# A four-layer graph network: attention run head by head instead of two heads at a time

## The chip, the cores and the metric

One core of a Trainium2 chip runs the kernel. Its engines are TensorE (PE, with weight loads PEld), VectorE (DVE), ScalarE (ACT), GpSimd (POOL) and SyncE (SP). The metric is the device time of one execution in microseconds (us), as the median of several runs.

## The reference

Eight graphs of 1024 nodes with 128 features; `adj` is a 0/1 matrix of 1024 x 1024 for each. Four residual layers follow one another, each behind a layer norm and (but for the last) a ReLU.

```python
h = jnp.maximum(_layernorm(x, axis=-1), 0.0)
x = x + _L0_gnn_ref(adj, h, W, b)        # max over the first 25 neighbours, then a dense layer
h = jnp.maximum(_layernorm(x, axis=-1), 0.0)
x = x + _L1_gnn_ref(h, adj, W, a)        # e = relu(s_i + t_j), masked softmax, att @ (h W), elu
h = jnp.maximum(_layernorm(x, axis=-1), 0.0)
x = x + _L2_gnn_ref(h, adj, W, a)        # the same with a leaky relu, no elu
h = jnp.maximum(_layernorm(x, axis=-1), 0.0)
x = x + _L3_gnn_ref(h, adj, Wq, bq, Wk, bk, Wv, bv, Wo, bo)
# the last one: 8 heads of D = 16
scores = jnp.einsum('bhnd,bhmd->bhnm', q, k) / math.sqrt(D)
scores = jnp.where(adjacency[:, None] == 0, -jnp.inf, scores)
out = jnp.einsum('bhnm,bhmd->bhnd', jax.nn.softmax(scores, axis=-1), v)
out = out.transpose(0, 2, 1, 3).reshape(b, n, e) @ Wo.T + bo
```

## The kernel before

The whole program is written out by hand: each engine has its own sequence of instructions (`stages` for each engine), and semaphores join them. A sequence runs in program order, so where a piece of work is written sets when it can run.

The graphs run one after another. Beside graph g the gathering layer of the next graph (called a, `beside`) is worked off in small pieces, and beside that the keys and neighbour lists of the one after (called n, `ahead`). For the gathering layer DVE makes lists of the 25 nearest neighbours (`lists`, in pieces; `list_piece` picks eight more at a time), POOL gathers 25 rows for each of 8 tiles by indirect transfers (line 462) into one of two buffers, and DVE folds the rows to their maximum (`fold_rows` in three parts, `reduce_rows` for all three). A buffer is free for the next gather but one when its fold is done.

The two additive layers each begin with row maxima (`add_max`, line 764), then a row of column maxima (`add_row`, line 788), then 8 tiles of logits (`add_logits`, line 800, over two pairs of PSUM banks filled by the bias matmuls of lines 1612 and 1614), an exponential on ACT and the weighing matmuls (line 1578).

The heads (`attend`) are worked off in four groups of two. A softmax needs its row's maximum first. For the two heads of the first group, `first_scores` (line 1651) computes all scores once alone and DVE takes the maxima over full rows of 1024 (line 879, which includes adding the mask). For later groups, `next_scores` (line 1665) computes score halves of 512 into two PSUM banks beside the current group's work, one at each slot of a step, and DVE takes their maxima (line 887). The maxima are rounded in three terms (lines 894 to 902) and moved under the queries (`max_rows`), so that the scores proper (line 1689) already have them subtracted; line 1691 adds the mask. ACT exponentiates each tile of 1024 columns (line 1235). TensorE then makes the sums over the keys (line 1702), four matmuls side by side in column tiles: two heads by two halves of the queries. Steps alternate between the two heads of the group. At the end `project` transposes the sums, DVE divides by the denominators (`normalise`), and `out_project` applies the last matrix.

ACT also makes the next graph's mask `mb` (line 1127) out of the integer matrix, one tile at a time, from two buffers that it refills itself (`load_mask`, line 1136); a mask tile can be overwritten when the last head's maxima have used it. `apply_first` (line 1064) normalises the next graph's input tiles of the first additive layer.

## Time and profile before

| | |
|---|---|
| median of 3 runs | 2749.56 us (2739.7 to 2752.41) |
| the profiled execution | 2753.43 us |
| its span, first to last instruction | 2751.3 us |
| mean granted TensorE clock | 0.869 of full speed |
| busy PE / DVE / ACT / POOL | 2036.8 / 1997.8 / 1219.0 / 1572.7 us |
| busy shares | 74% / 73% / 44% / 57% |

The profile is of one execution. The busy shares are means over stages in which different engines set the pace, so they do not say by themselves what an edit is worth; the rows below are taken stage by stage from the second graph (graph 1).

### The profile page before, as it was taken

How to read it: one execution, taken by the hardware profiler on the slowest of the kernel's cores; microseconds unless marked ns; L12 is line 12 of the kernel's file. 1: busy time of each engine (PE TensorE's matmuls, PEld its weight loads, DVE VectorE, ACT ScalarE, POOL GpSimd, SP SyncE). 2: the span in 40 equal slices, each digit the busy share in tenths (PEclk: the TensorE clock that was granted, in tenths of full speed). 3: DMA queues.
4: the chain of work that ended last, by engine and by line, in shares of the span. 5: the costliest groups of instructions: out<-in, count | busy, mean ns of one | idle time of the engine just before them, and what ended most of it. 6: DMA issues, size and time to landing. Idle time of an engine off the chain costs nothing.

```text
span 2751.3 us, 40534 instructions
## 1 busy us (share of the span) xinstructions
PE 2036.8 (74%) x11756; PEld 994.2 (36%) x11756; DVE 1997.8 (73%) x6135; ACT 1219.0 (44%) x1489; POOL 1572.7 (57%) x1608
## 2 busy tenths in 40 slices
PE   2111446798769877897769877998789886987698
PEld 1000234233533354234523354325523452335322
DVE  8433537888888877887788878887888867745663
ACT  3200313267326743465326733475336722572254
POOL 4777777675757576667657576657667576200000
PEclk9999867699869987798869977898779987997699
DMA  5556436744575446734574456634673457210100
GB/s 159 120 67 57 81 59 72 109 79 101 71 99 82 108 71 92 90 107 75 68 101 73 107 70 100 91 107 73 68 112 68 84 50 98 22 47 8 30 19 8
DMA packets 122220, 213.56 MB, mean 78 GB/s; under 512 B 41795, under 2 KB 67525, under 8 KB 121989
## 3 DMA queue, kind: packets, MB, share of 16 engines
q0 software_dynamic: 51200, 104.96, 35.9%
q1 hardware_dynamic: 60036, 70.77, 8.2%
q10 hardware_dynamic: 10752, 35.13, 4.0%
q8 instruction: 98, 1.61, 0.2%
q14 instruction: 134, 1.09, 0.1%
HBM read 176.75 MB, written 8.39 MB: 67 GB/s over the span
## 4 chain that ended last, share of the span: by engine, by line
PE 52%; DVE 14%; issue 12%; POOL 9%; ACT 8%; DMA 2%; ACTq 1%; DVEq 0%; SPq 0%; POOLq 0%
POOL rows L462 9%; PE ps L1702 8%; PE ps L1578 8%; PE ps L1689 7%; PE ps L1665 7%; PE ps L1691 7%; PE ps L1612 3%; ACT U L1235 3%; DVE U L879 3%; PE ps L1614 2%; PE ps L1651 2%; DVE parts L764 1%; PE ps L1527 1%; ACT U L1221 1%; PE ps L1517 1%
## 5 line engine op out<-in xcount | busy, mean ns | idle before, releaser
L462 POOL DMA_INDIRECT rows<-hscr,idx x1600 | 1571.6, 982 | 783.8 <-issue 618.6
L1235 ACT ACTIVATE U<-ps 128x1024 f32<-128x1024 f32 x512 | 521.5, 1023 | 351.0 <-PE ps L1691 338.4
L887 DVE CUSTOM_DVE_ANT_0 junk<-ps,mb 128x512 bf16<-128x512 f32 x768 | 511.6, 692 | 142.7 <-PE ps L1665 135.3
L1689 PE MATMUL ps<-U 99*128 99x512 bf16 x1024 | 398.4, 389 | 18.0 <-ACT U L1221 15.8
L1691 PE MATMUL ps<-mT,identbig 128*128 128x512 fp8e4 x1024 | 396.9, 388 | 0.0
L1665 PE MATMUL ps<-U 96*128 96x512 bf16 x768 | 300.1, 393 | 12.8 <-DVE mxp L887 4.7
L1702 PE MATMUL ps<-U,vaug 128*17 128x512 f32 x2048 | 270.1, 598 | 38.9 <-ACT U L1235 38.2
L1578 PEld LDWEIGHTS ps<-haug,U 128*128 128x128 f32 x2048 | 279.9, 212 | 3.7
L1578 PE MATMUL ps<-haug,U 128*128 128x131 f32 x2048 | 281.0, 297 | 0.0
L800 DVE SCALAR_TENSOR_TENSOR U<-U,dcs,ps 128x1024 f32<-128x1024 f32 x128 | 163.4, 1278 | 128.8 <-PE ps L1614 90.3
L675 DVE TENSOR_TENSOR rows<-rows 128x1536 f32<-128x1536 f32 x64 | 112.1, 1752 | 152.7 <-DMA rows<-hscr,idx 152.7
L1651 PE MATMUL ps<-U 96*128 96x512 bf16 x256 | 129.7, 623 | 79.4 <-DMA U<-parts 55.2
L1665 PEld LDWEIGHTS ps<-U 96*128 96x128 bf16 x768 | 74.9, 98 | 287.6 <-DVE mxp L887 228.5
L764 DVE CUSTOM_DVE_ANT_0 parts<-ps,mb 128x1024 bf16<-128x1024 f32 x128 | 149.1, 1221 | 40.3 <-PE ps L1527 28.5
L879 DVE CUSTOM_DVE_ANT_0 U<-ps,mb 128x1024 bf16<-128x1024 f32 x128 | 151.7, 1223 | 33.4 <-PE ps L1651 28.8
L1689 PEld LDWEIGHTS ps<-U 99*128 99x128 bf16 x1024 | 101.0, 99 | 198.1 <-issue 83.3
L1463 PE MATMUL ps<-ident,agg 128*128 128x128 f32 x64 | 21.0, 328 | 202.4 <-DVE xA L699 174.2
L1221 ACT ACTIVATE U<-ps 3x1024 bf16<-3x1024 bf16 x64 | 64.7, 1012 | 210.0 <-PE ps L1674 208.7
L1179 ACT ACTIVATE U<-U,dcs 128x1024 f32<-128x1024 f32 x64 | 73.5, 1148 | 169.3 <-DVE U L800 169.2
L1517 PE MATMUL ps<-ident,outT 128*128 128x128 f32 x192 | 41.9, 382 | 136.5 <-DVE outT L742 133.3
L1179 ACT ACTIVATE U<-U 128x1024 f32<-128x1024 f32 x64 | 67.6, 1056 | 169.2 <-DVE U L800 169.2
L1691 PEld LDWEIGHTS ps<-mT,identbig 128*128 128x128 bf16 x1024 | 101.8, 99 | 92.1 <-issue 6.7
(192 smaller groups left out, 2881.4 us busy)
## 6 DMA issues: line engine op xcount, KB each, us to landing
adjk<-in_adj SPq DMA_DIRECT2D x64, 512.0 KB
adjm<-in_adj ACTq DMA_DIRECT2D x64, 512.0 KB, 3.7
rows<-hscr,idx POOLq DMA_INDIRECT x1600
U<-parts SPq DMA_DIRECT2D x720, 32.0 KB
x<-in_x SPq DMA_DIRECT2D x8, 512.0 KB, 4.3
hscr<-hA SPq DMA_DIRECT2D x8, 512.0 KB
out_x<-U SPq DMA_DIRECT2D x8, 512.0 KB, 3.3
U<-parts ACTq DMA_DIRECT2D x48, 32.0 KB
```

The source lines that it names most:

```text
L462: pool.indirect_dma_start(out=rows[:, t % 2, k * C:(k + 1) * C], out_offset=None, in_=hscr[par][:, :], in_offset=bass.IndirectOffsetOnAxis ...
L764: V.tensor_tensor_reduce(out=junk_add[:, t % 2, :], in0=banks(MXB), in1=mb[:, t, :], scale=1.0, scalar=-HUGE, op0=ALU.add, op1=ALU.max, ac ...
L800: V.scalar_tensor_tensor(out=Z[:, jt % 2, :], in0=NS, scalar=dcs[:, 0, jt:jt + 1], in1=banks(zbank(l, jt)), op0=ALU.max, op1=ALU.add).then ...
L879: V.tensor_tensor_reduce(out=junk_first[:, v % 2, :], in0=banks(2 * (v % 2)), in1=mb[:, t, :], scale=1.0, scalar=-HUGE, op0=ALU.add, op1=A ...
L887: V.tensor_tensor_reduce(out=junk[:, n * HALF:(n + 1) * HALF], in0=ps[:, MXB + n, :], in1=mb[:, t, n * HALF:(n + 1) * HALF], scale=1.0, sc ...
L1235: A.activation(PT3[:, n % 2, 2 * m:2 * m + 2, :], ps[:, 2 * m:2 * m + 2, :], ACT.Exp).then_inc(p_ready.sem, 1)
L1578: last = M(o, PT[:, jt, t * P:(t + 1) * P], haug[:, jt, :], start=(l == 0 and jt == 0 and t == t0), stop=(jt == T - 1 and t == t1 - 1))
L1651: last = M(ps[:, 2 * (v % 2) + n, :], stackq[0:KQ, h, t * P:(t + 1) * P], stackk[0:KQ, h, n * HALF:(n + 1) * HALF], start=True, stop=True)
L1665: M(ps[:, MXB + n, :], stackq[0:KQ, h, t * P:(t + 1) * P], stackk[0:KQ, h, n * HALF:(n + 1) * HALF], start=True, stop=True).then_inc(mx_fu ...
L1689: M(o, stackk[0:KS, h, k * P:(k + 1) * P], stackq[0:KS, h, ih * HALF:(ih + 1) * HALF], start=True, stop=False)
L1691: last = M(o, identbig[:, :], mT[:, k, ih * HALF:(ih + 1) * HALF], start=False, stop=True)
L1702: last = M(ps[32 * c:32 * c + VW, OUTB, :], vaug[:, k, grp * GH + c // 2, :], PT3[:, n % 2, c, :], start=(k == 0), stop=(k == T - 1), tile ...
```

## The change

The heads are run one at a time, eight tiles each. Only head 0's maxima are made alone; every other head's come from score halves beside the head ahead of it, three slots to a tile, in the first 16 slots. A tile's scores alternate between two pairs of banks, and four exponentiated tiles are held instead of two steps. Sums are made for two tiles of one head at once (the four column tiles are two tiles by two halves of the queries), so each half of a tile's keys has a partial sum; `merge_head` multiplies the sums with a matrix of zeros and ones that adds the two partial sums and transposes in one matmul. Heads 0 to 5 are merged beside head 7. The normalisation has three parts.

Round about, side work is placed anew. On ACT all eight masks of the next graph and the transfers that refill their buffers stand in the last two heads, and the normalised tiles ahead of the last exponentials. On DVE the folds and keys stand behind the odd heads, the list pieces are split further; those of the fourth list move from the end of the heads into the additive layers, and the fold of tile 1 ends behind the second and third logits of layer 0.

```diff
-MX0 = GH * T
-MXN = MX0 + (H - GH) * T * 2
+MX0 = T
+MXN = MX0 + (H - 1) * T * 2
...
-SLOTS = 5
+SLOTS = 3
+HELD = 4
+HPB = 3
+OW = T // 2 * 2 * VW
...
+            V.tensor_tensor(merge[:, 0:VW], ident[:, 0:VW], ident[:, 64:64 + VW], ALU.add)
+            V.tensor_tensor(merge[:, VW:2 * VW], ident[:, 32:32 + VW], ident[:, 96:96 + VW], ALU.add)
...
                     elif jt == 1:
                         if is_first(g):
                             beside(fold_rows, 1, 0)
-                        ahead(stats_A, par)
+                        beside(fold_rows, 1, 1)
                     elif jt == 2:
-                        if is_first(g):
-                            beside(fold_rows, 1, 1)
-                        else:
-                            beside(lists, 3, 1 - par, ROUNDS + 2, ROUNDS + 4)
+                        beside(fold_rows, 1, 2)
                         beside(finish_rows, 0, 1 - par)
                     elif jt == 3:
-                        if is_first(g):
-                            beside(fold_rows, 1, 2)
-                        else:
-                            beside(lists, 3, 1 - par, ROUNDS + 4)
-                        ahead(scales_A)
+                        ahead(stats_A, par)
                     elif jt == 4:
                         beside(fold_rows, 2, 0)
                     elif jt == 5:
-                        beside(fold_rows, 2, 1)
+                        ahead(scales_A)
                     elif jt == 6:
                         ahead(make_key, 0, ABANK)
+                        beside(fold_rows, 2, 1)
                     else:
                         beside(fold_rows, 2, 2)
+                        if not_first(g):
+                            beside(lists, 3, 1 - par, 0, 2)
 
                 def beside_second(jt):
-                    if jt == 1:
+                    if jt == 0:
+                        if not_first(g):
+                            beside(lists, 3, 1 - par, ROUNDS + 2, ROUNDS + 4)
+                    elif jt == 1:
+                        if not_first(g):
+                            beside(lists, 3, 1 - par, ROUNDS + 4)
                         beside(finish_rows, 2, 1 - par)
-                    if jt == 5:
+                    elif jt == 5:
                         ahead(make_key, 2, ABANK)
-                    ahead(list_piece, 0, par, jt)
+                    if jt in (2, 3, 4, 5, 6, 7):
+                        ahead(lists, 0, par, *((0, 1), (1, 2), (2, 4), (4, 5), (5, 6), (6, 8))[jt - 2])
...
                 add_row(g, 1)
+                if not_first(g):
+                    beside(lists, 3, 1 - par, 2, ROUNDS + 2)
                 add_logits(g, 1, beside_second)
...
                 ahead(lists, 1, par, 0, 2)
-                head_max(g, 0, lambda: None)
+                head_max(g, 0)
                 beside(finish_rows, 4, 1 - par)
                 beside(reduce_rows, 5)
-                head_max(g, 1, lambda: beside(finish_rows, 5, 1 - par))
+                head_max(g, 1)
+                beside(finish_rows, 5, 1 - par)
                 ahead(lists, 1, par, 2, 4)
+                head_max(g, 2)
                 ahead(make_key, 4, ABANK)
                 beside(reduce_rows, 6)
-                head_max(g, 2, lambda: beside(finish_rows, 6, 1 - par))
+                head_max(g, 3)
+                beside(finish_rows, 6, 1 - par)
+                ahead(lists, 1, par, 4, 6)
+                head_max(g, 4)
                 ahead(make_key, 5, ABANK)
                 beside(reduce_rows, 7)
-                head_max(g, 3, lambda: beside(finish_rows, 7, 1 - par))
+                head_max(g, 5)
+                beside(finish_rows, 7, 1 - par)
+                ahead(lists, 1, par, 6)
+                head_max(g, 6)
                 ahead(make_key, 6, ABANK)
-                ahead(lists, 1, par, 4)
+                ahead(lists, 2, par, 0, 2)
+                head_max(g, 7)
+                ahead(make_key, 7, ABANK)
                 beside(mark_empties, 1 - par)
-                ahead(lists, 2, par)
+                beside(norm_rows_B, 0)
                 ahead(reduce_rows, 0)
-                ahead(make_key, 7, ABANK)
-                beside(norm_rows_B, 0)
-                ahead(lists, 3, par, 0, ROUNDS + 2)
-                normalise(g)
-                ahead(reduce_rows, 1)
+                ahead(lists, 2, par, 2, 7)
+                normalise(g, 0)
+                normalise(g, 1)
+                ahead(lists, 2, par, 7)
+                normalise(g, 2)
+                ahead(fold_rows, 1, 0)
...
+            def exps(g, h, beside_tile):
                 for k in range(T):
-                    n = grp * T + k
-                    for m in range(GH):
-                        act.wait_ge(st_full.sem, st_full.of(g, 2 * n + m + 1))
-                        if n >= 2 and m == 0:
-                            act.wait_ge(pv3_done.sem, pv3_done.of(g, n - 1))
-                        A.activation(PT3[:, n % 2, 2 * m:2 * m + 2, :], ps[:, 2 * m:2 * m + 2, :],
-                                     ACT.Exp).then_inc(p_ready.sem, 1)
-                        if k == 0 and m == 0 and grp > 0:
-                            out_copy(g, grp - 1)
-                        beside_half(2 * k + m)
+                    n = h * T + k
+                    act.wait_ge(st_full.sem, st_full.of(g, n + 1))
+                    if n >= HELD:
+                        act.wait_ge(pv3_done.sem, pv3_done.of(g, (n - HELD) // 2 + 1))
+                    A.activation(PT3[:, n % HELD, :, :], ps[:, 2 * (n % 2):2 * (n % 2) + 2, :], ACT.Exp).then_inc(p_ready.sem, 1)
+                    if k == 1 and h > 0:
+                        out_copy(g, h - 1)
+                    if k == T - 2 and h < H - 1:
+                        max_rows(g, h + 1)
+                    beside_tile(h % 2 * T + k)
...
+                def last_two(half):
                     if half == 0:
                         ahead(adj_bits, 7)
-                    if half == 6:
+                    if half == 4:
                         ahead(adj_T, 7, ABANK)
-                    if half == 14:
+                    if half in (2, 3, 5, 6, 7, 8, 9, 10):
+                        t = (2, 3, 5, 6, 7, 8, 9, 10).index(half)
+                        beside(mask, t)
+                        if t + 2 < T:
+                            beside(load_mask, t + 2)
+                    if half == 12:
                         beside(empties_row)
-                    if half in (1, 3, 5, 7, 9):
-                        beside(mask, (half - 1) // 2 + 3)
-                    if half in (0, 2, 4, 6):
-                        beside(load_mask, half // 2 + 4)
-
-                exps(g, 3, masks)
-                out_copy(g, 3)
-                beside(apply_first, 0)
+                    if half in (13, 14):
+                        beside(apply_first, half - 13)
+
+                exps(g, H - 2, last_two)
+                exps(g, H - 1, last_two)
+                beside(relu_T, 0)
+                out_copy(g, H - 1)
                 beside(mask_T, 0)
-                beside(apply_first, 1)
                 att_evac(g)
-                beside(relu_T, 0)
...
+            def pair_sums(g, p):
+
+                h = p // (T // 2)
+                pe.wait_ge(p_ready.sem, p_ready.of(g, 2 * p + 2))
+                if p % (T // 2) == 0 and h > 0:
+                    pe.wait_ge(out_evac.sem, out_evac.of(g, h))
+                for c in range(4):
+                    n = 2 * p + c // 2
+                    last = M(ps[32 * c:32 * c + VW, OUTB, :], vaug[:, n % T, h, :], PT3[:, n % HELD, c % 2, :],
+                             start=(p % (T // 2) == 0), stop=(p % (T // 2) == T // 2 - 1), tile_position=(0, 32 * c))
+                last.then_inc(pv3_done.sem, 1)
...
+            def attend(g, h, beside_slot):
+
+                for k in range(T):
+                    n = h * T + k
+                    if n >= 2:
+                        pe.wait_ge(p_ready.sem, p_ready.of(g, n - 1))
                     if k == 0:
                         pe.wait_ge(m3_ready.sem, m3_ready.of(g, h + 1))
                     for ih in range(2):
+                        o = ps[:, 2 * (n % 2) + ih, :]
                         M(o, stackk[0:KS, h, k * P:(k + 1) * P], stackq[0:KS, h, ih * HALF:(ih + 1) * HALF],
                           start=True, stop=False)
                         last = M(o, identbig[:, :], mT[:, k, ih * HALF:(ih + 1) * HALF], start=False, stop=True)
                         if ih == 1:
                             last.then_inc(st_full.sem, 1)
+                        beside_slot(SLOTS * k + ih)
+                    if k % 2 == 1 and n >= 3:
+                        pair_sums(g, (n - 3) // 2)
                     beside_slot(SLOTS * k + 2)
+                    if k == T - 2 and h < H - 1:
+                        max_rows(g, h + 1)
+
...
+            def merge_head(g, h):
+
+                pe.wait_ge(out_evac.sem, out_evac.of(g, h + 1))
+                bank, h0 = ((MXB, 0), (MXB + 1, 3), (0, 6))[h // HPB]
+                if h == 0:
+                    pe.wait_ge(m3_ready.sem, m3_ready.of(g, H))
+                elif h == 6:
+                    pe.wait_ge(p_ready.sem, p_ready.of(g, H * T - 1))
+                for t in range(T // 2):
+                    c = (h - h0) * OW + t * 2 * VW
+                    last = M(ps[:, bank, c:c + 2 * VW], sums_of(h)[:, t * P:(t + 1) * P], merge[:, :], start=True, stop=True)
...
+                def besides(h, slot):
+                    grp, at = h // 2, h % 2 * SLOTS * T + slot
+                    if h < H - 1 and slot < 2 * T:
+                        next_scores(g, h + 1, slot)
+                    if h == H - 1 and slot % SLOTS == 2 and slot // SLOTS < 6:
+                        merge_head(g, slot // SLOTS)
+                    if grp < NG - 1:
+                        if at == 14:
+                            beside(agg_T, 5 + grp, n, 4 + grp)
+                        if at == 20:
+                            beside(agg_out, 5 + grp)
+                        if at == 29:
+                            ahead(word_T_beside, 4 + grp, a, 6 + grp)
+                        if at == 41:
+                            ahead(words, 4 + grp, ABANK)
+                    else:
+                        if at == 10:
+                            ahead(word_T_beside, 7, a, T)
+                        if at == 20:
+                            ahead(words, 7, ABANK)
+                        if at == 31:
+                            beside(erow_T, n)
+
+                for h in range(H):
+                    attend(g, h, lambda slot: besides(h, slot))
+                merge_head(g, 6)
                 beside(trans_x, 0)
+                pair_sums(g, H * T // 2 - 1)
+                beside(add_rows, 0)
+                merge_head(g, 7)
+                beside(mask_T, 0)
                 beside(mask_T, 1)
+                transpose_heads(g)
```

On TensorE, in the heads, the names are: U the stacked queries, keys or exponentials, mT the transposed mask, ps PSUM. Before, inside a group of two heads:

```order
L1689 MATMUL ps<-U 128x512
L1691 MATMUL ps<-mT,identbig 128x512
L1665 MATMUL ps<-U 128x512
L1689 MATMUL ps<-U 128x512
L1691 MATMUL ps<-mT,identbig 128x512
L1665 MATMUL ps<-U 128x512
L1702 MATMUL ps<-U,vaug 17x512 x4
L1665 MATMUL ps<-U 128x512
L1689 MATMUL ps<-U 128x512
L1691 MATMUL ps<-mT,identbig 128x512
```

After, an even tile of a head (line 1672 is the score half for a maximum, 1705 and 1707 the scores and the mask; the register rows set a wait):

```order
L1705 MATMUL ps<-U 128x512
L1707 MATMUL ps<-mT,identbig 128x512
L1671 REGISTER_ALU
L1672 MATMUL ps<-U 128x512
L1705 MATMUL ps<-U 128x512
L1707 MATMUL ps<-mT,identbig 128x512
L1671 REGISTER_ALU
L1672 MATMUL ps<-U 128x512
L1671 REGISTER_ALU
L1672 MATMUL ps<-U 128x512
```

The score halves for maxima, which stood apart, now come one behind the other at the end of each even tile in the first 16 slots; the sums stand between the last two halves of the odd tiles.

On DVE, at the start of the second additive layer, before (c3row is the row of column maxima, line 800 the logits, line 597 a list piece):

```order
L783 TENSOR_TENSOR c<-csc,c 128x8
L788 COPY c3row<-ps 3x1024
L800 SCALAR_TENSOR_TENSOR U<-U,dcs,ps 128x1024
L597 MAX wtop<-key 128x8 x2
L600 ISA
L602 MATCH_REPLACE key<-wtop,key 128x256
L600 REGISTER_ALU
L602 MATCH_REPLACE key<-wtop,key 128x256
L800 SCALAR_TENSOR_TENSOR U<-U,dcs,ps 128x1024
```

After (the first logits, now line 811, come behind all list rows of the pieces 2 to 5; the register rows set waits):

```order
L794 TENSOR_TENSOR c<-csc,c 128x8
L799 COPY c3row<-ps 3x1024
L604 REGISTER_ALU
L608 MAX wtop<-key 128x8
L604 REGISTER_ALU
L608 MAX wtop<-key 128x8
L611 REGISTER_ALU
L613 MATCH_REPLACE key<-wtop,key 128x256
L611 REGISTER_ALU
L613 MATCH_REPLACE key<-wtop,key 128x256
```

The list pieces stand ahead of the first logits, where before only one piece stood behind them.

On ACT, at the end of the heads of the first graph, before (mb the mask, adjm its buffer, U the exponentials, line 1235):

```order
L1127 ACTIVATE mb<-adjm 128x1024
L1235 ACTIVATE U<-ps 128x1024
L1104 ACTIVATE adjT<-ps 128x1024
L1136 DMA adjm<-in_adj 128x1024
L1235 ACTIVATE U<-ps 128x1024
L1127 ACTIVATE mb<-adjm 128x1024
L1235 ACTIVATE U<-ps 128x1024
L1136 DMA adjm<-in_adj 128x1024
L1235 ACTIVATE U<-ps 128x1024
L1127 ACTIVATE mb<-adjm 128x1024
```

After (1256 the exponential, 1148 the mask, 1157 the issue of a transfer, 1125 the adjacency's transpose, 1241 the maxima's rows):

```order
L1256 ACTIVATE U<-ps 128x1024
L1148 ACTIVATE mb<-adjm 128x1024
L1157 DMA adjm<-in_adj 128x1024
L1256 ACTIVATE U<-ps 128x1024
L1241 ACTIVATE U<-ps 3x1024
L1148 ACTIVATE mb<-adjm 128x1024
L1157 DMA adjm<-in_adj 128x1024
L1256 ACTIVATE U<-ps 128x1024
L1148 ACTIVATE mb<-adjm 128x1024
L1157 DMA adjm<-in_adj 128x1024
```

A transfer's issue, which stood an exponential behind the mask that frees its buffer, now comes right behind that mask.

## Rows read from the trace of the kernel before

**Rows 1.** Windows of graph 1: stretch, length, busy time (instructions) of each engine, TensorE clock, DMA

```profile
822.50:858.00 35.50, 34.90 (x198) 11.76 (x198) 29.30 (x86) 20.38 (x21) 23.59 (x25) 0.92 0.71 102
858.00:891.80 33.80, 32.54 (x202) 11.21 (x199) 28.84 (x81) 21.02 (x24) 24.17 (x24) 1.00 0.36 68
...
926.80:954.80 28.00, 23.74 (x144) 7.04 (x144) 26.93 (x126) 25.16 (x27) 9.07 (x10) 1.00 0.39 116
...
1023.00:1053.00 30.00, 25.90 (x115) 17.27 (x115) 23.96 (x55) 10.51 (x18) 23.13 (x23) 0.67 0.61 67
```

**Rows 2.** DVE timeline: start, duration, line, operation, [idle before, releaser]

```profile
807.01 1.22 DVE L879 CUSTOM_DVE_ANT_0 U<-ps,mb 128x1024 bf16<-128x1024 f32 x1
...
817.61 1.22 DVE L879 CUSTOM_DVE_ANT_0 U<-ps,mb 128x1024 bf16<-128x1024 f32 x1
```

**Rows 3.** PE timeline where the second pair of heads gives way to the third

```profile
893.61 0.38 PE L1665 MATMUL ps<-U 96*128 96x512 bf16 x1
894.24 0.39 PE L1665 MATMUL ps<-U 96*128 96x512 bf16 x1 [0.25 <-DVE mxp L887]
894.46 0.38 PE L1689 MATMUL ps<-U 99*128 99x512 bf16 x1
```

**Rows 4.** DVE timeline at the end of the third pair of heads

```profile
917.63 0.69 DVE L887 CUSTOM_DVE_ANT_0 junk<-ps,mb 128x512 bf16<-128x512 f32 x1
...
918.29 0.69 DVE L887 CUSTOM_DVE_ANT_0 junk<-ps,mb 128x512 bf16<-128x512 f32 x1
...
919.95 0.20 DVE L902 TENSOR_TENSOR m<-mneg,m 128x16 bf16<-128x16 f32 x1
```

**Rows 5.** DVE timeline, side work for the next graphs during the heads

```profile
855.67 1.75 DVE L675 TENSOR_TENSOR rows<-rows 128x1536 f32<-128x1536 f32 x1
...
859.50 0.29 DVE L689 TENSOR_TENSOR agg<-rows 128x128 f32<-128x128 f32 x1
...
930.23 0.74 DVE L597 MAX8 wtop<-key 128x8 f32<-128x256 f32 x2
...
935.55 0.48 DVE L597 MAX8 vals<-key 128x8 f32<-128x128 f32 x2
```

**Rows 6.** ACT timeline: start of the program, start and end of the fourth pair

```profile
59.91 1.05 ACT L1127 ACTIVATE mb<-adjm 128x1024 bf16<-128x1024 int32 x1
...
61.42 1.06 ACT L1127 ACTIVATE mb<-adjm 128x1024 bf16<-128x1024 int32 x1 [0.46 <-ACT mb L1127]
...
928.88 0.59 ACT L1226 ACTIVATE outT<-ps 128x512 f32<-128x512 f32 x1
...
957.00 1.65 ACT L1064 ACTIVATE outT<-xA,lnB 128x128 f32<-128x128 f32 x4 [0.40 <-PE ps L1723]
```

**Rows 7.** PE timeline ahead of layer 0's logits

```profile
975.95 0.61 PE L1560 MATMUL ps<-identb,c 128*3 128x128 bf16 x8 [0.56 <-DVE c L783]
```

**Rows 8.** DVE and PE timelines, start of the second additive layer

```profile
1041.42 0.68 DVE L788 COPY c3row<-ps 3x1024 bf16<-3x1024 bf16 x1 [1.10 <-PE ps L1560]
...
1046.02 0.63 PE L1612 MATMUL ps<-c3row,onesb 3*128 3x512 bf16 x1
...
1048.06 3.70 PE L1578 MATMUL ps<-haug,U 128*128 128x131 f32 x16
...
1054.00 1.96 PE L1578 MATMUL ps<-haug,U 128*128 128x131 f32 x16
```

**Rows 9.** POOL and DVE timelines and one window of line 462, gathers and folds

```profile
418.40 0.95 POOL L462 DMA_INDIRECT rows<-hscr,idx  x1 [0.30 <-issue]
...
424.50 1.76 DVE L675 TENSOR_TENSOR rows<-rows 128x1536 f32<-128x1536 f32 x1 [6.13 <-DMA rows<-hscr,idx]
...
975.20:1007.80 32.60, 25.28 (x25) 0.79 0.56 99
...
988.31 1.26 DVE L800 SCALAR_TENSOR_TENSOR U<-U,dcs,ps 128x1024 f32<-128x1024 f32 x1
...
1028.98 1.23 DVE L764 CUSTOM_DVE_ANT_0 parts<-ps,mb 128x1024 bf16<-128x1024 f32 x1 [1.61 <-PE ps L1527]
```

More of the change, by code:

```diff
@@ L1323, in stages @@
-                max_rows(g, 2)
-                def late_masks(half):
-                    bits_heads(6, half)
-                    if half in (11, 13, 15):
-                        beside(mask, (half - 11) // 2)
-                    if half in (12, 14):
-                        beside(load_mask, (half - 12) // 2 + 2)
-                exps(g, 2, late_masks)
-                max_rows(g, 3)
-                def masks(half):
+                for h in range(0, H - 2):
+                    exps(g, h, lambda half: bits_heads(4 + h // 2, half))
```

272 lines of the change are left out of this document (101 added, 171 removed).

## The prediction

> **What bounds it.** I read the windows by stage first [rows 1], since the engine that limits changes from stage to stage; then, where two engines are nearly even, the timeline of each at the place where the other waits. All times are those of graph 1, whose period (one eighth of the work) is like that of the other middle graphs.
>
> In two of the windows the heads are bound by TensorE: the second pair of heads (858.00 to 891.80) takes 33.8 us with PE busy 32.54; the first pair takes 35.5 [rows 1]. In the fourth pair PE has only 23.74 of 28.0 and ACT 25.16: the exponentials and, between them, the masks of the next graph are the limit there [rows 1]. Ahead of the heads the first pair's maxima are made alone, and DVE sets the pace: a full-width maximum takes 1.22, the eighth begins at 807.01, the sixteenth at 817.61 [rows 2]. In the additive layers the chain runs by turns over PE and DVE, and PE ran at a granted clock of 0.67 from 1023 to 1053 [rows 1].
>
> **Part a.** One head less alone. The eight maxima of the second head leave the entrance: 817.61 - 807.01 = 10.6 [rows 2]. They come back as 16 half-wide ones beside head 0's scores, so the price is in part b. I take -10.5.
>
> **Part b.** Heads 0 to 5 against the first three pairs. Before, they ran 822.50 to 926.80, 104.3 us. PE's work for two heads is unchanged: 32 score and mask matmuls, 32 score halves for maxima, 8 sum groups, so 32.5 busy [rows 1]. What changes is the order. Before, nearly all score halves for maxima (line 1665) are separated by two matmuls or more. Now in tiles 0, 2 and 4 of every head two of them stand back to back. One such pair exists before, where one pair of heads follows another: 893.61 to 894.24 is 0.63, with a wait named for DVE's maximum, while the matmul behind it follows after 0.22 [rows 3]. The reason is in the code: two banks, and the third half needs the maximum of the first. So each pair costs 0.63 - 0.22 = 0.41; six for two heads are 2.5, and 32.5 + 2.5 = 35.0. Three times 35.0 = 105.0, plus the 1.7 by which the first pair is longer than the second before [rows 1] (a cold start that stays).
>
> DVE is next. A half-wide maximum follows another after 918.29 - 917.63 = 0.66 [rows 4], six in two tiles are 4.0 of 4.4, so it keeps up while nothing else lies between. Of a head's 24 slots the last 8 have none: 2.67 tiles of 2.19 = 5.8, less 1.9 from the last maximum's start to the rounded result (918.29 to 920.15 [rows 4]), leaves 3.9. Behind the odd heads now stand a whole fold, 855.67 to 859.79 = 4.1 [rows 5], and a key made in two instructions of 256 columns, 0.8 by estimate (0.29 for 128 columns [rows 5], 0.4 for twice that): 4.9 against 3.9, late by 1.0 twice, and I add 0.6 for the first head. Together 105.0 + 1.7 + 2.6 = 109.3: +5.0. Below: nothing late and no cold start, +0.7; above: the fold is late behind every odd head in full, +8.
>
> **Part c.** Heads 6 and 7 against the last pair (28.0). ACT has 27 instructions in 25.16, 0.93 each [rows 1]. After: 16 exponentials, all 8 masks, three other copies (adjacency, its transpose, the maxima's rows) and two of the empties' row, 29 x 0.93 = 27.0. The transfers for the masks are now issued right behind the mask whose buffer they refill: mask, issue, mask is 61.42 - 59.91 = 1.51 at the start of the program [rows 6], 0.58 more than 0.93, and six of them are 3.5. Eight normalised tiles come in before the last exponential: 1.65 for four [rows 6], 3.3. Two copies of the sums, 0.59 each [rows 6], 1.2. The start until the first exponential, which stands ahead of the copy at 928.88 [rows 6]: 928.88 - 0.93 - 926.80 = 1.2. Of ACT's idle 28.0 - 25.16 = 2.8 [rows 1] I keep 1.6, since the tiles without masks still wait for PE. Sum 37.8: +9.8. The merging matmuls of heads 0 to 5 lie here beside ACT and cost nothing; were ACT not the limit, they would cost up to 1.8 (24 small matmuls). Bounds: +6.3 if the issues are hidden; +13 if the two mask buffers' transfers cannot follow eight masks in nine tiles.
>
> **Part d.** Last exponential to the first logits. The normalised tiles (3.3 on ACT) leave this stretch, two later parts of a fold (4.1 - 1.75 [rows 5]) leave DVE's queue, the half sums' transposes become merges. But the chain here runs over PE and ACT, and PE waited only 0.56 for DVE's column [rows 7]. I take -1.05, between -0.56 and -2.35.
>
> Heads: -10.5 + 5.0 + 9.8 - 1.05 = +3.25 a graph, seven times +22.8. The last graph has no masks or side work: -10.5, three waits of 0.41 for each of six heads (7.4) less the 5.0 of waits that the first three pairs had before (104.3 - 3 x 32.5 - 1.7), and 16 score halves in head 6 that now stand in the last pair (16 x 0.22 = 3.5) with three waits and the merges (3.0): about -1.6.
>
> **Part e.** List pieces ahead of layer 1's logits. Four pieces (5.3, 930.23 to 935.55 [rows 5]) now stand on DVE between the copy of the row (1041.42, 0.68) and the first logits; before, the first logits came there directly. PE's third bias at 1046.02 waits for them [rows 8], since the logits' banks are two. After: 1041.42 + 0.68 + 5.3 = 1047.4 for the first logits, 1.28 long, next bias 1048.8: +2.75 for six graphs (1 to 6), +16.5. Below 0 if the bias comes late anyway, which the row excludes; above +4.1.
>
> Here a page bears on it. The row: 16 weighing matmuls take 3.70 at 1048.06 and 1.96 at 1054.00 [rows 8], and the granted clock of that stretch is 0.67 [rows 1]: PE works at the lower of its two levels after it waited, and rises later. The Trainium skill (TensorE: Matmul & The Clock Gate, "HAM oscillation — how this bites in real kernels") says that waits between bursts of matmuls let the clock fall back, so that each burst starts cold; the trace agrees. By that a longer wait would cost a second cold block. The sum goes without it; as a rival it is 3.70 - 1.96 = 1.74 a graph [rows 8], 10 us for six.
>
> **Part f.** The second fold. It ended ahead of layer 0; now its two later parts stand behind logits 1 and 2. Logits 2 began at 988.31 [rows 9]; the last part ends about 990.4. Only then may POOL gather into this buffer. That gather began at 975.20 and took 32.60 [rows 9]. After: 990.4 + 32.6 + the landing 5.15 (424.50 less 419.35, the end of the last issue [rows 9]) + the fold 4.1 = 1032.3 before layer 1's maximum may begin, which began at 1028.98, and waited for PE then [rows 9]: +3.3, six graphs, +19.8. Bounds: 25 issues at 1.25 = 31.25, +1.9; a late queue, +4.5.
>
> **Sum.** 22.8 - 1.6 + 16.5 + 19.8 = +57.5. The profiled execution took 2753.4 (a span of 2751.3 and 2.1 around it), so by its own time the sum is 2811; it lies 3.9 above the median of the runs, 2749.6, and against that I forecast 2807.
>
> **Rivals.** About 0.5% (13.7 us) is what a measurement of this kernel can tell from no change.
> - A′, the mask issues are hidden behind the exponentials: 7 x 3.5 = 24 less, 2783. For it: ACT's idle time in the fourth pair could take the issues up; against: the mask at 61.42 began only 1.51 after that at 59.91, and waited for ACT's own work [rows 6].
> - B, parts e and f are hidden: -36, 2771. It needs PE to be late there by other work; the waits in [rows 8, 9] speak against it.
> - A′ with B: 2747, no change.
> - C, the clock rises a block later after part e, and transfers bind the masks (+2 a graph): +25, 2832.
> - R, faster: the score halves' bank comes free in time. A maximum is 0.69 on a pair's 0.63, but the mean spacing of the halves is 2.19/3 = 0.73. If PE catches up the pair's wait from its next one, and DVE's lateness likewise, part b loses 7.4 + 2.6 a graph: about -78, 2729. It decides once the matmul behind a pair begins under 0.3 after it. For it: ACT's exponentials, not PE, could carry the pace, with 16 in 28; against: PE busy 32.54 of 33.8 [rows 1]. With B: 2693.
>
> **The numbers.** A, the sum: .38 (its own range 2783 to 2832); A′ .09; B .13; A′ with B .09; C .10; R .13; R with B .08. Faster .21, same .09, slower .70. The range 2726 to 2838 takes in all but R with B and the upper part of C.
>
> **Right or wrong.** The maxima alone: eight rows instead of sixteen, 10.5 less. PE: 0.63 between adjacent score halves with a wait for DVE's maximum. ACT: heads 6 and 7 near 37.8 with mask to mask 1.5 where an issue lies between. DVE: 5.3 of list rows ahead of layer 1's first logits, PE waiting for them. The fold before layer 1's maximum waiting for a transfer. Wrong would be: PE without waits at the pairs, heads 6 and 7 under 32, or a fold 3 that finds its rows landed.

## The result

The changed kernel took 2818.04 us (median of 4 runs, 2815.6 to 2820.29) against 2746.59 us before: ratio 1.0267, 95% interval 1.0249 to 1.0285. Forecast were 2807 and a range of 2726 to 2838.

| | before | after |
|---|---|---|
| span of the profiled execution | 2751.3 | 2813.8 |
| mean granted clock | 0.869 | 0.876 |
| busy PE / DVE / ACT | 2036.8 / 1997.8 / 1219.0 | 2069.5 / 2028.8 / 1248.2 |

The period of graph 1, cut at the same events in both traces (the starts and ends of single instructions; in us):

| stretch of graph 1 | before | after | difference | forecast |
|---|---|---|---|---|
| first score alone to the first exponential | 27.83 | 17.28 | -10.6 | -10.5 (a) |
| first exponential of pair 1 to that of pair 4 | 102.87 | 106.69 | +3.8 | +5.0 (b) |
| first exponential of pair 4 to the last one's end | 26.87 | 38.85 | +12.0 | +9.8 (c) |
| to the first logits of layer 0 | 23.20 | 23.73 | +0.5 | -1.05 (d) |
| to layer 1's first maximum | 50.95 | 54.45 | +3.5 | +3.3 (f) |
| to layer 1's last logits | 38.14 | 39.94 | +1.8 | +2.75 (e) |
| to the next graph's first score | 30.07 | 29.86 | -0.2 | 0 |

The windows after, with the columns of [rows 1]; the first is the second pair of heads, the other the last pair:

```profile
855.90:891.50 35.60, 33.26 (x199) 11.41 (x198) 30.89 (x101) 21.50 (x23) 26.55 (x27) 1.00 0.41 88
...
927.00:966.00 39.00, 35.41 (x227) 15.56 (x226) 29.74 (x123) 32.21 (x39) 11.32 (x12) 0.96 0.36 114
```

PE has 2.3 us of idle time in the second pair at a full clock, where it had 1.3 [rows 1]. In the last pair PE is busy for 35.41, 11.7 more than in [rows 1]; the forecast looked at ACT there. PE's timeline of the changed kernel shows, in order, the first halves (line 1672) of a head that finds VectorE late with its maxima (line 894), a pair of adjacent score halves, and four merging matmuls (line 1727, two records each); the last three lines, layer 1's third bias (line 1624) and its weighing matmuls (line 1590), are taken up further down:

```profile
855.59 0.38 PE L1672 MATMUL ps<-U 96*128 96x512 bf16 x1
857.06 0.39 PE L1672 MATMUL ps<-U 96*128 96x512 bf16 x1 [1.09 <-DVE mxp L894]
...
861.00 0.38 PE L1672 MATMUL ps<-U 96*128 96x512 bf16 x1
861.62 0.39 PE L1672 MATMUL ps<-U 96*128 96x512 bf16 x1 [0.25 <-DVE mxp L894]
861.85 0.38 PE L1705 MATMUL ps<-U 99*128 99x512 bf16 x1
...
949.95 1.08 PE L1727 MATMUL ps<-merge,outT 128*128 128x34 f32 x8
950.86 0.38 PE L1705 MATMUL ps<-U 99*128 99x512 bf16 x1
...
1063.66 0.60 PE L1624 MATMUL ps<-c3row,onesb 3*128 3x512 bf16 x1 [2.31 <-DVE U L811]
...
1065.67 3.69 PE L1590 MATMUL ps<-haug,U 128*128 128x131 f32 x16
...
1070.92 1.28 PE L1590 MATMUL ps<-haug,U 128*128 128x131 f32 x10
```

The adjacent halves are 0.62 apart and the matmul behind them 0.23, as in [rows 3]. PE's groups by line, with their idle time and what ended it, give the sum of such waits, 49.3 us in the program (before, line 1665 waited 4.7 us for maxima). The second line is the transposes of a head's rounded maxima, which wait for VectorE's rounding:

```profile
L1672 PE MATMUL ps<-U 96*128 96x512 bf16 x896 | 349.7, 392 | 50.4 <-DVE mxp L894 49.3 <-issue 1.0
L1680 PE MATMUL ps<-identb,m 128*3 128x128 bf16 x512 | 42.2, 230 | 20.6 <-DVE m L909 20.6
```

ACT's timeline in heads 6 and 7 of graph 1, and at the end of the block in head 6 of graph 5 (line 1256 an exponential, 1148 a mask, 1157 the issue):

```profile
931.55 1.02 ACT L1256 ACTIVATE U<-ps 128x1024 f32<-128x1024 f32 x1 [0.79 <-PE ps L1707]
932.47 1.05 ACT L1148 ACTIVATE mb<-adjm 128x1024 bf16<-128x1024 int32 x1
933.72 0.35 ACTq L1157 DMA_DIRECT2D adjm<-in_adj  x1
934.25 1.02 ACT L1256 ACTIVATE U<-ps 128x1024 f32<-128x1024 f32 x1 [0.73 <-ACT mb L1148]
...
953.07 1.03 ACT L1256 ACTIVATE U<-ps 128x1024 f32<-128x1024 f32 x1
954.11 1.06 ACT L1148 ACTIVATE mb<-adjm 128x1024 bf16<-128x1024 int32 x1
955.07 1.00 ACT L1256 ACTIVATE U<-ps 128x1024 f32<-128x1024 f32 x1
...
2188.25 1.02 ACT L1256 ACTIVATE U<-ps 128x1024 f32<-128x1024 f32 x1
...
2190.73 1.02 ACT L1256 ACTIVATE U<-ps 128x1024 f32<-128x1024 f32 x1 [0.51 <-ACT mb L1148]
```

Exponential, mask, issue, exponential is 2.70; without an issue 2.00: 0.70 an issue, where 0.58 was forecast. In graph 5 the same four take 2.48, so 0.48 an issue. Graphs 1 to 4 run in a loop of the program, and there the trace has three register instructions around the issue; graph 5 stands outside the loop and has none.

The table's last pair, 38.85, holds for the graphs of the loop (38.8 to 38.9). Graphs 0 and 5 take 36.7, graph 6 36.3. In graphs 1 to 4 the granted clock also falls to 0.50 (1.2 GHz) for 3.41 us inside this stretch; in graphs 5 and 6 it does not, and in graph 0 only at the stretch's very end. Windows of graph 1, the second with the fall, behind a stretch in which PE waited 0.56 and 0.89 for ACT:

```profile
942.90:946.34 3.44, 2.07 (x16) 1.37 (x12) 2.92 (x22) 2.70 (x4) 0.00 (x0) 1.00 0.37 116
946.34:949.75 3.41, 3.33 (x12) 0.59 (x12) 3.31 (x5) 2.68 (x4) 0.00 (x0) 0.50 0.66 240
```

DVE's timeline shows the idle time ahead of the last normalisation, the late fold of tile 3 and the list pieces ahead of layer 1's logits:

```profile
972.47 0.26 DVE L918 RECIPROCAL rdh<-ps 128x16 f32<-128x16 f32 x1 [8.89 <-PE ps L1727]
...
1039.84 1.76 DVE L686 TENSOR_TENSOR rows<-rows 128x1536 f32<-128x1536 f32 x1 [4.24 <-DMA rows<-hscr,idx]
...
1044.09 1.22 DVE L775 CUSTOM_DVE_ANT_0 parts<-ps,mb 128x1024 bf16<-128x1024 f32 x1
...
1056.55 0.68 DVE L799 COPY c3row<-ps 3x1024 bf16<-3x1024 bf16 x1 [1.11 <-PE ps L1572]
1057.16 0.73 DVE L608 MAX8 wtop<-key 128x8 f32<-128x256 f32 x2
...
1062.34 1.27 DVE L811 SCALAR_TENSOR_TENSOR U<-U,dcs,ps 128x1024 f32<-128x1024 f32 x1
```

The list pieces (line 608) take 5.2, and PE's third bias waits 2.31 for the logits behind them. The maximum of layer 1 (line 775) now begins right behind the fold (line 686), which waited 4.24 for its transfer; in the six graphs of part f it waited 4.2 to 9.1, and before not at all.

### The profile page after: what moved, and what is told of

Read it like the earlier page. It is cut to its first block, busy times and chain, and to the rows that moved or that the text cites. A ratio compares the mean times of both kernels' runs of the same rounds, so it can differ in the third digit from the quotient of the medians.

```text
span 2813.8 us, 42258 instructions
## 1 busy us (share of the span) xinstructions
PE 2069.5 (74%) x12140; PEld 1049.0 (37%) x12140; DVE 2028.8 (72%) x6433; ACT 1248.2 (44%) x1521; POOL 1582.5 (56%) x1608
## 4 chain that ended last, share of the span: by engine, by line
PE 49%; DVE 16%; issue 12%; POOL 11%; ACT 6%; DMA 4%; ACTq 1%; DVEq 0%; SPq 0%; POOLq 0%
POOL rows L471 11%; PE ps L1691 7%; PE ps L1672 7%; PE ps L1590 6%; PE ps L1705 6%; PE ps L1707 6%; DVE junk L894 3%; PE ps L1624 3%; PE ps L1626 2%; DMA rows<-hscr,idx 2%; DVE U L886 1%; PE ps L1727 1%; PE ps L1658 1%; DVE rows L686 1%; ACT U L1256 1%
## 5 line engine op out<-in xcount | busy, mean ns | idle before, releaser
L894 DVE CUSTOM_DVE_ANT_0 junk<-ps,mb 128x512 bf16<-128x512 f32 x896 | 591.6, 691 | 136.3 <-PE ps L1672 130.4
L1705 PE MATMUL ps<-U 99*128 99x512 bf16 x1024 | 400.1, 391 | 17.1 <-ACT U L1241 11.4
L1672 PE MATMUL ps<-U 96*128 96x512 bf16 x896 | 349.7, 392 | 50.4 <-DVE mxp L894 49.3
L1691 PE MATMUL ps<-U,vaug 128*17 128x512 f32 x2048 | 276.6, 613 | 0.0
L686 DVE TENSOR_TENSOR rows<-rows 128x1536 f32<-128x1536 f32 x64 | 112.2, 1754 | 181.8 <-DMA rows<-hscr,idx 181.8
L1672 PEld LDWEIGHTS ps<-U 96*128 96x128 bf16 x896 | 87.6, 98 | 360.0 <-DVE mxp L894 321.1
L1475 PE MATMUL ps<-ident,agg 128*128 128x128 f32 x64 | 20.5, 320 | 200.4 <-DVE xA L710 172.1
L1200 ACT ACTIVATE U<-U,dcs 128x1024 f32<-128x1024 f32 x64 | 73.5, 1148 | 199.7 <-DVE U L811 199.2
L1139 ACT ACTIVATE aggT<-ps 128x128 f32<-128x128 f32 x64 | 17.6, 275 | 263.7 <-PE ps L1475 230.0
L1624 PE MATMUL ps<-c3row,onesb 3*128 3x512 bf16 x256 | 109.1, 462 | 26.1 <-DVE U L811 13.7
```

Of the source, the lines that this page charges most:

```text
L894: V.tensor_tensor_reduce(out=junk[:, n * HALF:(n + 1) * HALF], in0=ps[:, MXB + n, :], in1=mb[:, t, n * HALF:(n + 1) * HALF], scale=1.0, sc ...
L1200: A.activation(PT[:, jt, :], Z[:, jt % 2, :], ACT.Exp, **kw).then_inc(pt_ready.sem, 1)
L1624: last = M(bank(jt, n), onesb[0:3, :], c3row[:, n * HALF:(n + 1) * HALF], start=(jt >= 2), stop=(jt < 2))
L1672: M(ps[:, MXB + n, :], stackq[0:KQ, h, t * P:(t + 1) * P], stackk[0:KQ, h, n * HALF:(n + 1) * HALF], start=True, stop=True).then_inc(mx_fu ...
L1691: last = M(ps[32 * c:32 * c + VW, OUTB, :], vaug[:, n % T, h, :], PT3[:, n % HELD, c % 2, :], start=(p % (T // 2) == 0), stop=(p % (T // 2 ...
L1705: M(o, stackk[0:KS, h, k * P:(k + 1) * P], stackq[0:KS, h, ih * HALF:(ih + 1) * HALF], start=True, stop=False)
```

## The experiments

The theory is that of the prediction: five waits of their own, at the adjacent halves, the issues, the fold, the list pieces, and ACT's load in the last pair. Single edits of the changed kernel (2818 us) came first, then edits on top of one another.

**The fold whole, in VectorE's idle time**, ahead of the last normalisation instead of in three places.

```diff
-                        beside(fold_rows, 1, 1)
...
+                ahead(reduce_rows, 1)
                 normalise(g, 2)
-                ahead(fold_rows, 1, 0)
```

> The changed kernel with one edit: the fold of tile 1 is done whole, ahead of the last part of the normalisation, where VectorE is idle for 8.9 us. Theory (the late fold delays the gather of tile 3 and so layer 1's maxima by 4.5 us in six graphs): about -25 to -32 us, 2786 to 2793, and the fold of tile 3 no longer waits for a transfer. Rival (TensorE, at its lower clock there, sets layer 1's beginning anyway): less than -10 us.

2792.99 us (2792.38 to 2793.82), -25. DVE's folds waited 149.4 us for transfers instead of 181.8, and none of those ahead of layer 1's maxima waited any more. Of the 25, the stretches from layer 0's first logits to layer 1's first maximum give 20.0 in the traces. The theory holds.

**The list pieces, in the same idle time**, instead of ahead of layer 1's logits and at the end of layer 0.

```diff
-                            beside(lists, 3, 1 - par, 0, 2)
...
-                    beside(lists, 3, 1 - par, 2, ROUNDS + 2)
...
+                ahead(lists, 3, par, 0, ROUNDS + 2)
```

> The changed kernel with one edit: pieces 0 to 5 of the fourth list go from the additive layers to VectorE's idle time ahead of the last part of the normalisation. Theory (5.3 us of list pieces ahead of layer 1's logits delay TensorE): the stretch from layer 1's maxima to its first logits goes from 18.3 to 14.3, of which the next tiles give back up to 2: -11 to -23 us over six graphs, 2795 to 2807. Rival (the later tiles of layer 1 are short of VectorE time, so all is given back): within 5 us of the changed kernel.

2800.74 us (2794.8 to 2805.32), -17. Layer 1's maxima to its first logits: 14.3 instead of 18.3. The theory holds.

**The issues on SyncE** instead of ScalarE, ahead of the store of the last graph's output.

```diff
-                            beside(load_mask, t + 2)
...
+                    for t in range(2, T):
+                        load_mask(g, t)
```

> The changed kernel with one edit: the transfers that refill the mask buffers are issued by SyncE instead of ScalarE. Theory (an issue behind its mask holds ScalarE up by 0.70, six times): heads 6 and 7 go from 38.8 to between 34.6 and 36.1 us; seven graphs: -19 to -29 us, 2789 to 2799. Rival (the transfers of 3.5 us into two buffers set the pace of the masks, whoever issues them): less than -7 us, and ScalarE waits for the transfer instead.

2803.86 us (2803.21 to 2807.19), -14; the last pair of graph 1 takes 36.1 instead of 38.85. ACT's timeline has no gap at a mask any more, but two waits for the transfer:

```profile
946.09 1.06 ACT L1155 ACTIVATE mb<-adjm 128x1024 bf16<-128x1024 int32 x1 [1.08 <-DMA adjm<-in_adj]
...
951.27 1.06 ACT L1155 ACTIVATE mb<-adjm 128x1024 bf16<-128x1024 int32 x1 [0.70 <-DMA adjm<-in_adj]
```

Both explanations have a share. In graphs 1 to 4 the last pair is 2.5 to 3.1 shorter, near the least that the theory had (2.7); in graphs 0, 5 and 6, where it was 36.3 to 36.7 to begin with, it is at most 0.9 shorter, so the total came out 5 us under the theory's lower bound.

**The halves in adjacent twos**, two behind both halves of the scores, and in odd tiles two more behind the sums.

```diff
-                        beside_slot(SLOTS * k + ih)
...
+                    for i in range(2):
+                        beside_slot(SLOTS * k - odd + i)
...
```

> The changed kernel with one edit: the score halves for maxima are issued in adjacent twos (banks 0 and 1), two behind the scores of an even tile, two behind the scores and two behind the sums of an odd tile, so that the third in a row never follows at once. Theory (the wait for a bank at the third half costs 0.41 three times a head): the pairs of heads go from 35.5 to 33 us, three pairs a graph, 8 graphs: about -50 to -59 us against the changed kernel, 2760 to 2768. Rival (VectorE's pace is the limit, the wait only shows it): less than -15 us, with the wait moved to the first half of the next head.

2850.28 us (2847.62 to 2855.33), +32: a miss, for the theory and the rival. I had looked at the first half of each two alone. VectorE does them one after the other, so the second bank comes free 0.66 later than the first, and the second half of a two can wait again. The two shown is the second of a head, behind a fold:

```profile
861.27 0.39 PE L1672 MATMUL ps<-U 96*128 96x512 bf16 x1 [0.60 <-DVE mxp L894]
861.89 0.39 PE L1672 MATMUL ps<-U 96*128 96x512 bf16 x1 [0.22 <-DVE mxp L894]
```

Not every two waits so. Line 1672's waits come to 48.3 us in all, no more than the 50.4 of the changed kernel; those at the transposes rose from 20.6 to 35.8, and the first three pairs of graph 1 take 36.6 to 37.2. Some 11 of the 32 lie in the last pairs: in graphs 3 and 4 the granted clock falls to 0.50 for 10.2 and 17.1 us there, and they take 42.7 and 45.9. What makes it fall was not tried.

**Shorter maxima**, over half of the columns; the kernel leaves out the other half.

```diff
-                                out=junk[:, n * HALF:(n + 1) * HALF], in0=ps[:, MXB + n, :],
+                                out=junk[:, n * HALF:n * HALF + HALF // 2], in0=ps[:, MXB + n, 0:HALF // 2],
...
```

> The changed kernel with one part of the computation left out: the maxima of heads 1 to 7 are taken over 256 of each 512 columns, and not below -30, so that VectorE is done with a half in about 0.4 instead of 0.69 us; TensorE's instructions are the same. Theory (adjacent score halves wait for VectorE's maximum, and VectorE is late behind its side work): the second and third pairs of heads go from 35.6 to between 32.6 and 33.2 us, 8 graphs with three pairs: -55 to -70 us against the changed kernel, 2748 to 2763. Rival (0.63 between two adjacent halves is TensorE's or a bank's own, or ScalarE sets the pace): less than -15 us, with 0.6 between the halves still.

2768.04 us (2765.87 to 2772.89), -50. TensorE's instructions and their order are those of the changed kernel; what goes is the wait:

```profile
L1672 PE MATMUL ps<-U 96*128 96x512 bf16 x896 | 347.4, 394 | 7.5 <-DVE mxp L894 7.3
```

49.3 to 7.3 is -42 of the -50. The pairs of graph 1 take 33.85 to 33.92, not 33: PE's own work was put some 1 us too low. The rival falls.

**VectorE's side work in even portions.**

```diff
                 ahead(lists, 1, par, 2, 3)
+                beside(fold_rows, 6, 0)
                 head_max(g, 2)
...
```

> The changed kernel with one edit: the first part of the folds of tiles 6 and 7 and single list pieces are moved so that VectorE's side work between two heads' maxima is 3.2 to 4.3 us instead of 3.1 and 4.9 by turns. Theory (VectorE is about 1 us late at the start of every second head): -1 us at two places in seven graphs, -10 to -16 us, 2802 to 2808, and the wait of 1.09 at the first score halves of a head gone. Rival (the lateness is caught up by the next waits of the same head): within 4 us of the changed kernel.

2807.78 us (2798.98 to 2811.29), -10, the lower end of what was expected; but the waits at the halves (line 1678 in this run) only fell from 50.4 to 45.9. Of the pairs of graph 1 the first two kept 35.4 and 35.6, and the third went from 35.5 to 34.8; over the graphs the third pairs give 3.9 in the traces. It is not settled where the rest is from.

**The three edits together, masks at wider steps.** The edits of the first three runs, the list pieces shared out over three idle places, and the masks at tiles 2, 3, 5, 6, 7, 9, 10 and 12 of the last two heads.

> The changed kernel with three edits together and the masks spread: SyncE issues the masks' transfers, the masks stand at wider steps of the last two heads, the fold of tile 1 is done whole inside the normalisation, the pieces of the fourth list go to idle places of VectorE (three ahead of the last normalisation, two behind the first logits of layer 0, one at its end). Theory (the prices add up, since each is a wait of its own): 2818 - 14 - 25 - 17, and 1.8 us of transfer waits in seven graphs, 2749. Rival (the same idle time of VectorE would have to hide all, so that one gain eats the other): above 2775.

2763.04 us (2760.73 to 2764.36), ratio to before 1.0059 (1.0042 to 1.0076). The gains add up (-56 by the single runs, -55 here), but the wider steps gave little: the last pair takes 35.6, 0.5 less than with the issues alone on SyncE.

**GpSimd makes four masks.** On top of that.

```diff
...
+                pool.tensor_scalar(mb[:, t, :], adjm[:, t % 2, :], BIG, -BIG, ALU.mult, ALU.add).then_inc(mb_made.sem, 1)
...
```

> The kernel of the three edits together, and GpSimd makes the first four of a graph's eight mask tiles, in the 27 us in which it waits for a gather's buffer. Theory (ScalarE's work is what the last two heads last): four masks of 0.93 less, 7 x 3.7 = -26 us against the run with the three edits. Rival (GpSimd takes over 2.5 us for a mask tile and delays the gather, or holds VectorE up): no gain or a loss.

2760.68 us (2760.2 to 2771.34): no gain. The windows of the last pair, first with the three edits, then with GpSimd's masks:

```profile
920.10:955.70 35.60, 33.54 (x227) 15.34 (x226) 32.05 (x120) 32.13 (x39) 9.21 (x8) 1.00 0.37 118
```

```profile
920.20:955.80 35.60, 33.53 (x227) 15.34 (x226) 32.04 (x120) 28.36 (x35) 13.43 (x12) 1.00 0.35 118
```

ACT has 3.8 us less to do, and the stretch lasts as long to the tenth. The rival had the number, not the reason: a mask takes GpSimd 1.05 us, and ACT is not the limit any more, PE is, with 33.5 of 35.6. A new theory: the merges make it so.

**Every merge twice.** On the kernel with the three edits.

```diff
-                for t in range(T // 2):
+                for t in range(T):
+                    t = t % (T // 2)
```

> The kernel of the three edits (2763 us), with every merging matmul issued twice with the same result. Theory (with the transfers off ScalarE, TensorE sets the length of the last two heads, and four merges take 0.8 to 0.9 us there): 6 x 0.87 = 5.2 us in the last two heads and up to 1.7 behind them, eight graphs: +40 to +55 us, 2803 to 2818. Rival (ScalarE is the limit, as forecast, and merges lie beside it): under +15 us.

2811.94 us (2809.38 to 2817.87), +49; the last pair of graph 1 goes from 35.58 to 40.95, by 5.4, and six heads' merges are 6 x 0.91 = 5.5. On this kernel the merges are on the path, in full.

**Another order of the halves.** On the three edits; the pairs are a tile and a place in it, -1 ahead of the scores, 2 behind the sums.

```diff
+            NEXT = [(0, -1), (0, 0), (0, 1), (1, 0), (1, 1), (1, 2), (2, 0), (2, 1), (3, 0), (3, 1), (3, 2), (4, 0), (4, 1),
+                    (5, 0), (5, 1), (5, 2)]
```

> The kernel of the three edits (2763 us), with another order of the score halves for maxima: never two in a row; one stands ahead of a head's first scores, two behind the scores of an even tile's halves, three in an odd tile, the third behind the sums. Theory (three adjacent halves a head cost 0.41 each): 2.2 us less for two heads, 6 to 8 a graph, -45 to -60 us, 2703 to 2718. Rival (VectorE's maxima and the side work behind each head fill its whole time, and any order meets it): within 15 us of the kernel of the three edits, with one long wait at a head's first half.

2764.43 us (2756.75 to 2771.51): no change, as the rival had it. The waits at the halves fell from 50.0 to 23.0 us for VectorE's maxima, and those at the transposes of the rounded maxima rose from 20.5 to 65.7:

```profile
L1679 PE MATMUL ps<-U 96*128 96x512 bf16 x896 | 351.6, 394 | 32.7 <-DVE mxp L901 23.0 <-ACT U L1250 9.5
L1687 PE MATMUL ps<-identb,m 128*3 128x128 bf16 x512 | 42.2, 230 | 65.7 <-DVE m L916 65.7
```

**The same order, and side work between the maxima**, behind the fifth of a head (one of five such lines).

```diff
+                head_max(g, 1, (lambda: beside(fold_rows, 5, 2),))
```

> The same order, and VectorE's side work spread: the last part of each fold and two list pieces go between two maxima, where TensorE makes sums, and the first parts are spread evenly. Theory: what the order alone leaves of waits at a head's first half (about 1 us in every second head) goes, -10 to -20 us against the order alone. Rival (VectorE is not late any more): within 5 us of the order alone.

2743.7 us (2735.92 to 2751.51), -21, ratio to before 0.9991 (0.9975 to 1.0007). The waits at the halves for VectorE's maxima fell to 10.9; those at the transposes stayed, 68.4.

**The transposes a tile later**, ahead of the sums. On that kernel.

```diff
-                    if k == T - 2 and h < H - 1:
+                    if k == T - 1 and h < H - 1:
                         max_rows(g, h + 1)
```

> The kernel with the new order and the spread side work (2744 us), and one edit: the transposes of a head's rounded maxima, for which TensorE waits 0.6 to 1.1 us behind tile 6 of every head, stand behind the scores of tile 7, ahead of the sums. Theory (the wait is for VectorE's rounding, and a tile of scores covers it; ScalarE's copy of the rows then still ends before the next head's scores): 0.5 to 0.8 us for seven heads of eight graphs, -28 to -45 us, 2699 to 2716, faster than both kernels. Rival (VectorE fills the whole head by now, so the time comes back as waits at the next head's first halves): within 10 us of 2744.

2734.59 us (2730.83 to 2753.78), ratio to before 0.9969 (0.9954 to 0.9984): 0.3% under the kernel before, with an interval that leaves out 1. Of the 28 to 45 us expected it gave 9, so the rival holds. PE's groups:

```profile
L1685 PE MATMUL ps<-U 96*128 96x512 bf16 x896 | 349.8, 391 | 50.8 <-ACT U L1256 27.6 <-DVE mxp L901 18.9 <-issue 4.1
...
L1693 PE MATMUL ps<-identb,m 128*3 128x128 bf16 x512 | 42.2, 230 | 24.6 <-DVE m L919 24.1
```

The transposes wait 44 us less; the halves 30 more, for ACT's copy of the rows and again for the maxima.

## Why the prediction was right, and where it was not

- **Part a**: eight maxima alone instead of sixteen, -10.6. As forecast.
- **Part b**: the cause holds, shown by the shorter maxima: 0.62 at each adjacent pair, VectorE late with the bank. That each adjacent pair has a price of its own does not hold: with another order alone the time stayed, and the waits went to other places, until VectorE's side work was spread as well. The size was 1.2 too high, and errors in it cancelled in part. A pair of heads takes 35.5 to 35.7 where 35.0 was put, since PE is busy for 33.3 and not 32.5. The 1.7 of the first pair did not come on top: in the changed kernel all three are equally long. The forecast wait of 1.0 behind a fold is there (1.09), but even portions shortened only the third pair, by 0.7, so most of it seems to stand in place of other waits of that head.
- **Part c**: the step that failed is that the merges "lie here beside ACT and cost nothing" and would cost up to 1.8 else. Four take 0.91, the six heads' merges 5.5 in this stretch, and eight graphs doubled cost 49 us on the kernel with the three edits, where PE holds the stretch at 35.6 and less work on ACT gave nothing. The halves of head 7, 16 x 0.22 = 3.5, were left out of this part too; with the merges they are 9.0 of the 9.8 by which PE's busy time rose there (23.74 [rows 1] to 33.54). The sum over ACT's instructions (37.8) came near the 38.85 of graph 1, since ACT with its issues was the longer of two nearly equal engines, but how near is in part luck: the sum had no fall of the clock and took an issue from the start of the program, outside the loop. Graphs 0 and 5, outside the loop and at full clock but for the end of graph 0, take 36.7. Six issues of 0.22 more are 1.3 of the 2.2 between; how much the clock adds was not tried. Of the +12.0, 3.2 came back in graph 1 with the issues off ACT and the masks at wider steps, and 8.7 stayed.
- **Part d**: +0.5 in place of -1.05. The last exponential to the first maximum did get 0.9 shorter, but from there to the logits it is 1.4 longer, with the mask's transposes ahead of the bias on PE. That the mask's place is the cause was not tried.
- **Part e**: the first logits are 4.0 later, as the sum had it; the later tiles of layer 1 give 2.1 back, which I had put at 1.3. Over six graphs the two come to 11.4 in the traces where 16.5 was forecast. The run without the pieces gave 17, 15.5 of it in these two stretches, since layer 1's later tiles kept 3.9 of what they had given back.
- **Part f**: +3.5 where +3.3 was forecast, and by the same steps: the gather begins 12.6 after the first logits (12.4 in the sum), and its rows land 4.5 after the last issue. Over the graphs the stretch came out dearer, 28 where 19.8 was forecast, 8.4 of it in a single graph. The run without the delay gave 25, of which 20 in this stretch.
- **Rival C** had the clock rise a block later. After the long wait the first 16 weighing matmuls took 3.69, as they took 3.70 before [rows 8], and the next 16 took 1.96, as at the end of [rows 8] (the rows above show the first ten, 1.28): nothing more was lost. The granted clock was 0.52 over the first 16 and 1.00 over those ten; before, 0.50 over the first 16 and 1.00 over the next. The Trainium skill (TensorE: Matmul & The Clock Gate, "HAM oscillation — how this bites in real kernels") has a wait between bursts of matmuls let the clock fall back, so that the next burst starts cold; the trace agrees, in both kernels. That a longer wait costs a second cold block was the prediction's own step, and the trace shows only the one that was there already.
- **Rival R** would decide under 0.3 us behind a pair; it is 0.62 with the maxima as they are, so it fell. The order, the side work and the later transposes together brought 28 of its 78 us (2763 to 2735). The order without the side work gave nothing; that side work without the order was not tried.

The sum was 57.5; the medians differ by 71 and the spans of the two profiled executions by 62.5. That the sum is so near is in part luck, since its errors cancel. Over all graphs of the traces part b cost 22 where 35 was forecast and part e 11 for 16.5, but part c 79 for 69 and part f 28 for 20. The first six graphs lost 8.5 to 12.2 each, where 9.3 was forecast (3.25 + 2.75 + 3.3). The seventh, with neither part e nor f, gained 0.6 where a loss of 3.25 was forecast; the last lost 3.0 where a gain of 1.6 was.

## What to carry over

Work that is taken from a stretch of its own and put "beside" other work is paid for there: 10.6 us at the entrance were saved, and the same maxima's score halves cost PE 3.5 and some waits in every graph, the merges 5.5. Where two engines are nearly even in a stretch, sum both, with every small instruction priced from a row of its own shape or its nearest neighbour: relief on one then shows the other. The row must have the same surroundings too: an issue outside the program's loop took 0.48, inside it 0.70. And when a chain alternates between two engines over two buffers, look for the work that makes the other engine late: here moving a wait (another order alone, 0 us) gave nothing until that work had moved as well (-21 us).

## What the hardware showed

A merging matmul streams only 34 columns, but four of them take 0.91 us (949.95 to 950.86). In the trace of before eight transposes of 128 columns took 0.92, so that a merge costs two transposes:

```profile
955.87 1.09 PE L1723 MATMUL ps<-ident,outT 128*128 128x128 f32 x8
956.79 0.61 PE L1500 MATMUL ps<-identb,mb 128*128 128x128 bf16 x8
```

Both have eight records, 0.11 apart, with 34 columns as with 128: a merge is two records and a transpose one. Each record has a load of 128 x 128 float32 weights, and the loads fill the time, first of the merges and then of the transposes before:

```profile
949.94 0.97 PEld L1727 LDWEIGHTS ps<-merge,outT 128*128 128x128 f32 x8 [1.56 <-issue]
```

```profile
955.86 0.86 PEld L1723 LDWEIGHTS ps<-ident,outT 128*128 128x128 f32 x8 [0.85 <-issue]
```

So the columns do not set the price; that the loads do is what the rows suggest, and no run changed them.

GpSimd's mask tiles (13.43 - 9.21 = 4.2 us of its busy time for four) were no burden to VectorE there, which was busy for 32.05 and 32.04.
